# Ternary network: the second layer norm's weight and bias move to VectorE in two steps, and the steps around them are reordered

## The edit

VectorE multiplies by the layer norm's weight (`scale`: subtract the mean, times the weight, in `h`) and adds its bias (`shift`: times 1/sd, plus the bias, into `g`). GpSimd keeps only the addition of `b2`. The squares of batch b stand behind each silu of batch b + 1. On VectorE the residual sums are split in two pairs, and the normalisation of the next rows stands ahead of the shift and of the second pair.

```diff
--- before.py
+++ after.py
@@ -710,10 +710,9 @@
         h_act = st.sem("h_act")
         var2 = st.sem("var2")
         sd2 = st.sem("sd2")
-        h_norm = st.sem("h_norm")
         h_ln = st.sem("h_ln")
         o_ready, added = st.sem("o_ready"), st.sem("added")
-        v_own, g_own = st.sem("v_own"), st.sem("g_own")
+        v_own = st.sem("v_own")
         block = st.block()
         HALF = F_IN // 2
 
@@ -751,19 +750,11 @@
 
         @block.gpsimd
         def _(pool):
-            own = Chain(pool, g_own, TT)
             pool.wait_ge(rows_in, 33)
             with pool.Fori(0, B) as b:
-                own.turn(b)
-                for i in range(TT):
-                    pool.wait_ge(h_norm, 1 + TT * b + i + 1)
-                    own.inc(pool.tensor_tensor(g[:, i, :], g[:, i, :], rows[:, 1, :], ALU.mult))
-                    own.wait()
-                    pool.tensor_tensor(g[:, i, :], g[:, i, :], rows[:, 2, :], ALU.add).then_inc(h_ln, 1)
                 pool.wait_ge(x_in_s, 1 + 16 * b + 16)
                 for i in range(TT):
                     pool.tensor_tensor(x[:, i, :], x[:, i, :], b2[:, :], ALU.add).then_inc(b2_added, 1)
-                own.end()
 
         @block.scalar
         def _(act):
@@ -795,23 +786,27 @@
                     act.activation(q1T[:, 2 * k:2 * k + 2, :], ps[:, 4 + k, :].bitcast(BF16),
                                    ACT.Copy).then_inc(first.moved, 1)
 
+            def squares(b, i):
+                act.wait_ge(h_ln, 1 + TT * b + i + 1)
+                second.square(act, b, g, i)
+
             def first_half(b):
                 for i in range(TT):
                     act.wait_ge(h_raw, 1 + 2 * TT * b + 2 * i + 2)
                     act.activation(h[:, i, :], h[:, i, :], ACT.Silu).then_inc(silu_done, 1)
+                    if not isinstance(b, int) or b:
+                        squares(b - 1, i)
                 for i in range(TT):
                     act.wait_ge(silu_done, 1 + TT * b + i + 1)
                     act.activation(h[:, i, :], h[:, i, :], ACT.Gelu).then_inc(h_act, 1)
                 if isinstance(b, int) and b == 0:
                     ternary(1, "w2T")
+                if not isinstance(b, int) or b:
+                    second.root(act, b - 1)
                 act.wait_ge(var2, 1 + b + 1)
                 act.activation(sd[:, :], mv[:, :, 1], ACT.Sqrt, bias=eps).then_inc(sd2, 1)
 
             def second_half(b):
-                for i in range(TT):
-                    act.wait_ge(h_ln, 1 + TT * b + i + 1)
-                    second.square(act, b, g, i)
-                second.root(act, b)
                 for i in range(TT):
                     act.wait_ge(second.clipped, 1 + TT * b + i + 1)
                     act.wait_ge(second.turned, 1 + 2 * TT * b + max(2 * (i - 1), 0))
@@ -831,6 +826,9 @@
                 quantise_rows(b + 2)
             first_half(B - 1)
             second_half(B - 2)
+            for i in range(TT):
+                squares(B - 1, i)
+            second.root(act, B - 1)
             second_half(B - 1)
 
         @block.tensor
@@ -899,7 +897,7 @@
 
         @block.vector
         def _(dve):
-            own = Chain(dve, v_own, 50)
+            own = Chain(dve, v_own, 54)
 
             def ternary_grid(k, n):
 
@@ -917,12 +915,14 @@
                 dve.wait_ge(ln_in, 1 + 16 * b + 16)
                 ln.statistics(dve, own, ln.xn).then_inc(ln.var_ready, 1)
 
-            def quantise_rows(b):
+            def normalise_rows(b):
                 dve.wait_ge(ln.sd_ready, 1 + b + 1)
                 ln.normalise(dve, own, ln.xn, ln.xn).then_inc(ln.xn_ready, 1)
                 dve.wait_ge(ln.xn_ready, 1 + b + 1)
                 for i in range(TT):
                     first.largest(dve, own, ln.xn, i)
+
+            def quantise_rows(b):
                 if isinstance(b, int) and b == 0:
                     dve.wait_ge(w1_summed, 1 + HC)
                     dve.tensor_reduce(w_sums[:, 0:1], w1_sums[:, :], AX.X, ALU.add).then_inc(w_summed[0], 1)
@@ -954,14 +954,21 @@
                     last = dve.bn_aggr(mv[:, i, :], stats[:, i, :, :].rearrange("p a s -> p (a s)"))
                 last.then_inc(var2, 1)
 
-            def normalise(b):
-                dve.wait_ge(sd2, 1 + b + 1)
-                own.inc(dve.reciprocal(rstd[:, :], sd[:, :]))
-                own.wait()
-                for i in range(TT):
+            def scale(b):
+                dve.wait_ge(var2, 1 + b + 1)
+                for i in range(TT):
+                    own.inc(dve.scalar_tensor_tensor(h[:, i, :], h[:, i, :], mv[:, i, 0:1], rows[:, 1, :],
+                                                     ALU.subtract, ALU.mult))
+
+            def shift(b, tiles=range(TT)):
+                if tiles[0] == 0:
+                    dve.wait_ge(sd2, 1 + b + 1)
+                    own.inc(dve.reciprocal(rstd[:, :], sd[:, :]))
+                    own.wait()
+                for i in tiles:
                     dve.wait_ge(second.q_ready, 1 + TT * b - TT + i + 1 if not isinstance(b, int) or b else 1)
-                    dve.tensor_scalar(g[:, i, :], h[:, i, :], mv[:, i, 0:1], rstd[:, i:i + 1],
-                                      ALU.subtract, ALU.mult).then_inc(h_norm, 1)
+                    dve.scalar_tensor_tensor(g[:, i, :], h[:, i, :], rstd[:, i:i + 1], rows[:, 2, :],
+                                             ALU.mult, ALU.add).then_inc(h_ln, 1)
 
             def largest(b, i):
                 dve.wait_ge(h_ln, 1 + TT * b + i + 1)
@@ -972,33 +979,41 @@
                 for i in range(TT):
                     second.to_grid(dve, own, g, i)
 
-            def add(b):
-                for i in range(TT):
+            def add(b, tiles=range(TT)):
+                for i in tiles:
                     dve.wait_ge(o_ready, 1 + TT * b + i + 1)
                     dve.wait_ge(b2_added, 1 + TT * b + TT)
                     dve.scalar_tensor_tensor(x[:, i, :], ps[:, 6 + i % 2, :], second.c[:, i:i + 1], x[:, i, :],
                                              ALU.mult, ALU.add).then_inc(added, 1)
 
             statistics(0)
+            normalise_rows(0)
             quantise_rows(0)
             first_half(0, lambda i: ternary_grid(1, "w2T") if i == TT - 1 else None)
+            scale(0)
+            statistics(1)
+            normalise_rows(1)
             dve.wait_ge(w_done[1], 2)
-            normalise(0)
-            statistics(1)
+            shift(0)
             quantise_rows(1)
             with dve.Fori(0, B - 2) as b:
                 own.turn(b)
                 first_half(b + 1, lambda i: largest(b, i))
                 quantise(b)
-                normalise(b + 1)
+                scale(b + 1)
+                add(b, (0, 1))
                 statistics(b + 2)
-                add(b)
+                normalise_rows(b + 2)
+                shift(b + 1, (0, 1))
                 quantise_rows(b + 2)
+                add(b, (2, 3))
+                shift(b + 1, (2, 3))
                 own.end()
             own.turn(B - 2)
             first_half(B - 1, lambda i: largest(B - 2, i))
             quantise(B - 2)
-            normalise(B - 1)
+            scale(B - 1)
+            shift(B - 1)
             add(B - 2)
             for i in range(TT):
                 largest(B - 1, i)
```

## The computation

```python
x = x + _L0_ffn_ref(_layernorm(x, axis=-1), w1, b1, ln_g, ln_b, w2, b2)

def rms_norm(x):
    return x * jax.lax.rsqrt(jnp.mean(x * x, axis=-1, keepdims=True) + EPS)
def act_quant(x):
    scale = 127.0 / jnp.clip(jnp.max(jnp.abs(x), axis=-1, keepdims=True), 1e-05)
    return jnp.clip(jnp.round(x * scale), -128.0, 127.0) / scale
def weight_quant(w):
    scale = 1.0 / jnp.clip(jnp.mean(jnp.abs(w)), 1e-05)
    return jnp.clip(jnp.round(w * scale), -1.0, 1.0) / scale
def bitlinear158(x, w, b):
    return jnp.einsum('bsd,od->bso', act_quant(rms_norm(x)), weight_quant(w)) + b
h = jax.nn.silu(bitlinear158(x, w1, b1))       # 4 x 512 rows, 512 -> 2048
h = jax.nn.gelu(h, approximate=False)
h = layer_norm(h, ln_g, ln_b)                  # (h - mu) * rsqrt(var + EPS) * g + b
return bitlinear158(h, w2, b2)                 # 2048 -> 512
```

## Baseline

| | us |
|---|---|
| median of 3 executions | 5599.33 (5598.62 to 5599.75) |
| the profiled execution, its own time | 5594.76 |
| its span in the trace | 5592.9 |
| PE busy over the span | 4361.9 (78%) |
| VectorE (DVE) busy | 2891.5 (52%) |
| ScalarE (ACT) busy | 1866.1 (33%) |
| GpSimd (POOL) busy | 1691.2 (30%) |
| stretch 775 to 890 us, about one turn of the ternary loop: DVE, ACT, POOL, PE busy | 73.75, 50.18, 43.78, 43.77 of 115 |
| granted TensorE clock in that stretch | 0.67 of full speed |

### One profiled run, no edit

One profiled execution on the slowest core, in us unless ns is written; L12 is line 12 of the kernel. 1 busy time (PEld: TensorE's weight loads), 2 busy tenths in 40 slices (PEclk: granted clock), 3 DMA queues, 4 the chain that ended last, 5 costly groups with the idle time before them and its releaser, 6 DMA issues. The chain is left out here.

```text
span 5592.9 us, 52505 instructions
## 1 busy us (share of the span) xinstructions
PE 4361.9 (78%) x14031; PEld 2219.7 (40%) x14032; DVE 2891.5 (52%) x4199; ACT 1866.1 (33%) x3158; POOL 1691.2 (30%) x1220
## 2 busy tenths in 40 slices
PE   5657423357867677768999999999996589999996
PEld 2323211122323223224554554554553445555553
DVE  6772476639678594864544554454452462222222
ACT  2322343434243333323533442452451002222221
POOL 0000034319377391950000000000000076656663
PEclk8879756679989898889999999999997589999998
DMA  1003300030010102002001000000003028888876
GB/s 46 30 8 122 145 8 30 23 130 0 25 58 15 68 0 83 0 31 111 1 23 38 1 23 23 16 6 35 14 1 136 0 58 201 193 203 202 198 140 157
DMA packets 163481, 363.76 MB, mean 65 GB/s; under 512 B 12016, under 2 KB 47472, under 8 KB 156016
## 3 DMA queue, kind: packets, MB, share of 16 engines
q1 hardware_dynamic: 120304, 261.05, 13.7%
q0 software_dynamic: 43008, 100.69, 9.4%
HBM read 272.57 MB, written 89.13 MB: 65 GB/s over the span
## 5 line engine op out<-in xcount | busy, mean ns | idle before, releaser
L1264 PE MATMUL ps<-mb_ring,ident 128*128 128x512 f32 x1024 | 545.3, 681 | 318.6 <-POOL mb_ring L1153 274.7
L1908 POOL TENSOR_SCALAR rt_at_row<-rt_count,rt_slot_row 128x128 f32<-128x128 f32 x128 | 83.0, 667 | 2032.3 <-DVE rt_entry L2147 2031.4
L1144 POOL TENSOR_TENSOR mb_ring<-mb_u,mb_bcs 128x2048 f32<-128x2048 f32 x128 | 578.1, 4519 | 31.3 <-PE ps L1264 30.5
L2402 PE MATMUL ps<-sp_w_gu,sp_xgT 128*128 x1536 | 529.8, 488 | 2.7 <-ACT sp_xgT L2353 2.6
L1264 PEld LDWEIGHTS ps<-mb_ring,ident 128*128 128x128 f32 x1024 | 209.8, 215 | 651.5 <-POOL mb_ring L1153 300.4
L1204 ACT ACTIVATE ps<-mb_dt,mb_neg_a 128x511 f32<-128x511 f32 x512 | 329.5, 681 | 324.2 <-DVE ps L1301 234.1
L1632 PE MATMUL ps<-ca_pT,ca_v 128*128 128x512 f32 (+3 forms) x1024 | 410.9, 525 | 0.6 <-ACT ca_pT L1529 0.5
L1518 ACT ACTIVATE ca_prob<-ps,ca_ntop,ca_q_scale 128x640 f32<-128x640 f32 (+3 forms) x256 | 267.6, 1045 | 416.9 <-DVE ca_ntop L1719 335.3
L1301 DVE TENSOR_TENSOR_SCAN ps<-ps,mb_ring 128x1024 f32<-128x1024 f32 x160 | 367.4, 2296 | 60.5 <-ACT ps L1204 55.0
L2331 POOL DMA_INDIRECT out_rows<-sp_y,sp_out_idx x192 | 308.2, 1605 | 176.5 <-POOL sp_out_idx L2325 162.8
L2420 PE MATMUL ps<-sp_w_d,sp_hidT 96*128 x768 | 361.2, 593 | 0.0
(11 more groups left out here) (392 smaller groups left out, 7653.3 us busy)
## 6 DMA issues: line engine op xcount, KB each, us to landing
sp_w_gu<-in_guT SPq DMA_DIRECT2D x64, 768.0 KB, 6.8
mb_bcs<-bc_rows SPq DMA_DIRECT2D x32, 1024.0 KB, 11.3
sp_w_d<-in_downT SPq DMA_DIRECT2D x64, 384.0 KB, 8.8
mb_ring<-residual SPq DMA_DIRECT2D x8, 1024.0 KB, 5.6
sp_parts<-out_rows SPq DMA_DIRECT2D x8, 1024.0 KB, 7.5
tm_x_rows<-in_x SPq DMA_DIRECT2D x4, 1024.0 KB, 5.1
residual<-tm_x SPq DMA_DIRECT2D x4, 1024.0 KB, 4.4
ma_ln_xn<-residual SPq DMA_DIRECT2D x4, 1024.0 KB, 6.9
```

The costliest lines, as they stand in the source:

```text
L1144: pool.tensor_tensor(ring[:, s:s + 2, :, :].rearrange("p s n t -> p (s n) t"), u[:, d % 2, :].rearrange("p (a t) -> p a t", a=1).to_broadc ...
L1264: last = pe.matmul(ps[:, d % 2, :], ident, slot(k)[:, i, :], start=(j == 0 and i == 0), stop=(j == PU - 1 and i == 1))
L2402: last = pe.matmul(ps[:, 2 + s % 2, 0:2 * FI], xgT[:, s % 2, c, :], w_gu[:, w * HC + c, :], start=(c == 0), stop=(c == HC - 1))
```

## A guess before measuring

VectorE was taken as the chain in the ternary network (some 500 of 5599 us), stretched by GpSimd. Two turns 54, head about 18 and tail 8 sum to 80 us: predicted 5519 us, range 5507 to 5534.

## Measured

Run time went down by 1.6%.

| | us |
|---|---|
| median after | 5512.59 (5508.77 to 5514.40, 4 runs) |
| median before, same series | 5598.98 (5596.11 to 5599.75, 4 runs) |
| ratio | 0.9843, 95% interval 0.9828 to 0.9859 |
| difference of the medians | 86.4 us faster |
| the profiled execution's span | 5510.5 |

A forecast was written before the change was run, and what follows sets the result against it.

The forecast's parts named there:

- That GpSimd stretches VectorE: Ternary network: VectorE's two-scalar operations average 2980 and 2005 ns beside GpSimd multiplies of 5032 ns, stretched by GpSimd.
- Eight three-operand steps at 2.3 us: VectorE, per batch: eight steps over 2048 at 2.3 us each, 18.4 us in place of four stretched ones (11.9).
- The squares, 6.7 us a batch: Second layer's grid: the 8.87 us wait for the squares' root goes, gelus start 2.1 us later; net 6.7 us.
- A turn 27 us shorter: Loop of the ternary network: last 512-wide grid step ends near 853, not 879.84; 27 us per turn, 54 for two.
- The head, 18 us: Ternary network, batch 0 to 1: with the same stretched steps, a gain of about 18 us.
- The tail, 8 us: Ternary network's end: gains 8 us; last shift stands ahead of residual sums matmuls wait for, bias add collides with factors.
- The sum: Whole kernel: two turns, head and tail together give 80 us, so 5519 us.
- The strongest way to the other side: VectorE's 32 three-operand steps themselves take about 5.5 us, costing 102 us more: 5621 us; slower by over 0.2%: chance 0.03.

## Review

### Why the prediction was right, and which of its terms were off

**The main cause.** The kernel became 86.4 us faster (5598.98 to 5512.59), and 85.9 us of that lie in the ternary stage. The main cause is that GpSimd no longer multiplies and adds 128x2048 tiles beside VectorE; while it did, VectorE and GpSimd held each other up. With the layer norm's weight and bias left out of the kernel before, and nothing else changed, it took 5538.67 us, and the ternary stage was 58.6 us shorter; VectorE had waited for GpSimd's results for only 2.8 us of these. Doing that arithmetic on VectorE costs 20.4 us of it again (the stage takes 397.4 us with the two steps alone and 377.1 without any), so the move alone is worth 38.2 us in the stage; as a kernel it measured 5558.45 us, 40 us less than before. The move is the largest of three parts, and it is less than half of the whole: the squares between the silus give 20.6 us and VectorE's order 27.1 us. 38.2 + 20.6 + 27.1 = 85.9. The last two were measured by putting each back, alone and together, in the faster kernel; what they would give while GpSimd still multiplies was not run.

The forecast added up three stretches of the stage: the head (from the first batch's matmul sums to the second's), two turns of the loop, and the tail (from the last batch's first matmul sum to the last store).

**That GpSimd stretches VectorE.** The prediction read this from two-scalar operations of 2980 and 2005 ns beside GpSimd's 5032 ns multiplies. Right: with the GpSimd work gone, the same operations took 1344 and 542 ns. With GpSimd's work put back on scrap data into the faster kernel, four VectorE steps took 17.6 us, which is close to the 18.1 us of their own 9.1 and two GpSimd operations of 4.5 end to end, and the kernel took 5618.85 us. The Trainium skill, "SBUF — State Buffer", section "SBUF: two separate sides", says that the port pair shared by the two engines is an exclusive lock held for a whole instruction and that "the other fully blocks". The trace agrees, with the 17.6 us.

**Eight three-operand steps at 2.3 us.** Right: 2346 and 2347 ns. The sizes that the trace before has of such a step, 743 ns for 512 elements and 1278 ns for 1024, give 2348 ns on a straight line. They add work to the engine that sets the pace (18.8 us a batch for 11.9, or for 5.4 undisturbed), and with nothing else changed that work costs the 20.4 us above; the change gains all the same because what they replace was held up by GpSimd.

**The squares, 6.7 us a batch.** Right: with them put back alone the kernel took 5530.31 us, and the three stretches that hold a second-layer grid were 6.8 to 6.9 us longer.

**A turn 27 us shorter.** The mechanism was right, the size a little low: 29.1 and 27.6. In the first turn the stretch up to the second layer's grid gave 8.1 us and not 6.7. One of those 1.4 us is VectorE's second wait for the first layer's matmuls, 0.65 us where it was 1.67; TensorE's granted clock around it was 0.94 of full speed (751.2 to 753.2 us) and 0.62 before (772.5 to 775.5 us). The stretch from there to the last 512-wide grid step gave 21.0 and not 20.1. The rows' normalisation gave 4.8 of these (6.74 to 1.91 us). The steps between the squares' root of the rows and their grid gave 3.7 (4.99 to 1.30 us): in the kernel before they ran beside GpSimd's bias add, and in the faster one the bias add comes later, beside the next matmul sums. The forecast names no such gain. With VectorE's order put back alone the kernel took 5542.90 us and a turn was 11.5 to 13.2 us longer.

**The head, 18 us.** Right: 18.5.

**The tail, 8 us.** This is the term that was most mis-sized: 10.7. The forecast held the gain down for two reasons, and neither made the tail slower than it was before. The first was that the last shift stands ahead of residual sums that matmuls wait for. TensorE did stand still until one was done, but as long as in the kernel before (8.37 and 8.43 us). The second was that GpSimd's bias add collides with the factors, the small steps ahead of the last grid. These rows are of the tail of the kernel before:

```profile
1071.39 5.47 PE L884 MATMUL ps<-ff_tern_w2T,ff_q2T 128*128 128x512 bf16 x16 [8.43 <-DVE ff_x L979]
...
1093.11 2.29 DVE L675 TENSOR_REDUCE ff_quant_amax<-ff_g 128x1 f32<-128x2048 f32 x1 [2.78 <-POOL ff_g L762]
...
1096.20 1.19 DVE L684 TENSOR_SCALAR ff_quant_step<-ff_quant_step 128x4 f32<-128x4 f32 x1
```

and these of the tail of the kernel after:

```profile
986.38 5.58 PE L882 MATMUL ps<-ff_tern_w2T,ff_q2T 128*128 128x512 bf16 x16 [8.37 <-DVE ff_x L986]
...
1007.94 0.17 DVE L684 TENSOR_SCALAR ff_quant_step<-ff_quant_step 128x4 f32<-128x4 f32 x1
...
1008.87 8.82 POOL L757 TENSOR_TENSOR ff_x<-ff_x,ff_b 128x512 f32<-128x512 f32 x4 [77.59 <-DMA ff_x<-residual]
1010.00 2.17 DVE L695 TENSOR_SCALAR ff_g<-ff_g 128x2048 f32<-128x2048 f32 x1
```

The collision with the factors was in the kernel before: they took 3.4 us there and 1.1 after. In the kernel after the bias add is issued at 1008.87, just behind them, and holds four grid steps instead, by 0.9 to 1.0 us each, of which 1.4 us reach the first residual sum. So the tail's 10.7 us are 7.0 for the squares, 3.0 for the last reductions, which had waited 2.78 us for GpSimd's result, and 2.2 for the factors, less 1.4 for the held grid steps (the rest of the tail differs by 0.2 us).

**The sum.** 80 us were forecast and 86.4 came; 5512.6 against 5519, inside the range. The terms that were low are the tail by 2.7, the turns by 2.7 together, the head by 0.5: 5.9 of the 6.4. The rest is within the scatter of the medians.

**The strongest way to the other side.** It said that three-operand steps as slow as the stretched ones would make 5621 us, and that only the bias add is left on GpSimd to cause that. The steps can be stretched: with the same amount of GpSimd work beside them the kernel took 5618.85 us. That this is so near 5621 is luck: the new steps took 59 us more in it, not 102, and the rows' normalisation 46 us more. The change is fast because the engine is emptied, not because the new steps are immune.

Left open: whether the stretching of the new steps needs a GpSimd operation that reads SBUF; only reading ones were run.

### What to carry to other kernels

Before moving work off the busiest engine to GpSimd, or leaving it there, look at the mean time of VectorE's unchanged operations with and without a GpSimd operation beside them; here GpSimd's work cost 58.6 us of the stage as a helper and 20.4 us as VectorE's own. Do not trust VectorE's busy sum for this: blocked time counts as busy, and the sum barely moved (2891.5 to 2880.8 us). Then order the long engine by who waits for it: what releases the next stretch's matmuls first, what nobody waits for into the gap behind.

### What the runs showed of the hardware

- Three-operand VectorE steps are not alike. One that reads a tile and a row tensor in SBUF (128x2048, 2346 ns alone) took up to 6617 ns beside GpSimd's 128x2048 operations. Residual sums, which read one tensor in PSUM and one in SBUF, ran beside one without loss (1.40 us for two).
- Blocking is by whole instructions and hits short ones hardest in proportion: in the head, four 128x512 normalisations that take 1.91 us alone took 15.18, nearly all of it waiting for three GpSimd operations of 4.5 us.
- GpSimd pays as well: 4.5 us operations were recorded at up to 6.56 us when a VectorE step held them off.
- Squares between silus brought no further table load: ScalarE's loads for the silus, the gelus and the roots of the second layer norm or its quantiser stayed four each, 1283 ns apiece.
